# Attention with transposing DMAs for x and the weight units, and x's statistics on ScalarE

### Which function is being tuned?

```python
# x: (2, 2048, 512), context: (2, 77, 512), 16 heads of 32
q = shape(layernorm(x) @ Wq) * 32 ** -0.5
scores = q @ k.T + mask                      # 77 keys
x = x + tanh(g_xattn) * (softmax(scores) @ v @ Wo)
x = x + tanh(g_ffn) * ffn(layernorm(x))      # three products with FP4-quantised x, h and weights
# fp4 of a block of 16: scale = max|v| / 6; round v / scale to the grid; times scale
```

### Which lines change?

The weight unit and x are no longer transposed by TensorE through PSUM. ScalarE and VectorE split the row-major w_q and xn into halves (in zTh and zTl), and SyncE's queue transposes each half by DMA into Fh, Fl, xTh and xTl. x's sum and sum of squares come from two ScalarE passes with an accumulator, three tiles ahead, in place of `bn_stats` and `bn_aggr`; GpSimd makes mean, variance and rstd of them. VectorE makes x's low half between `normalise` and `q_low`. The order of SyncE's list is written out; the condition for a load is the old one.

```diff
 SyncE: the function load is as before
             def load(j, a):
                 sp.wait_ge(x_in[a], 16 * j)
                 sp.wait_ge(unit_in[a], 16 * j)
                 sp.wait_ge(w_x_done, 2 * j + a - 1)
                 load_x(j, a)
                 load_unit(2 * j + a, a)
-            with sp.Fori(1, PAIRS) as j:
-                load(j, 0)
-                load(j, 1)
+            def turn_weight(u):
+                sp.wait_ge(wT_hi, u + 1)
+                sp.dma_start_transpose(by_chunk(Fh[:, u * D:(u + 1) * D]), w_h).then_inc(w_turned, 16)
+                sp.wait_ge(wT_lo, u + 1)
+                sp.dma_start_transpose(by_chunk(Fl[:, u * D:(u + 1) * D]), w_l).then_inc(w_turned, 16)
+            def turn_x(t):
+                sp.wait_ge(q_ps, t)
+                sp.wait_ge(xT_hi, t + 1)
+                sp.dma_start_transpose(by_chunk(xTh[:]), x_h).then_inc(x_turned, 16)
+                sp.wait_ge(xT_lo, t + 1)
+                sp.dma_start_transpose(by_chunk(xTl[:]), x_l).then_inc(x_turned, 16)
+            load(1, 0)
+            for t in range(TILES):
+                if t + 3 < TILES:
+                    load((t + 3) // 2, (t + 3) % 2)
...
+                if t == 0:
+                    turn_x(2)
+                turn_weight(t)
+                if 0 < t < TILES - 2:
+                    turn_x(t + 2)
 GpSimd
+            def row_mean(t, a):
+                pool.wait_ge(x_summed, t - 1)
+                nc.gpsimd.tensor_tensor(neg_mean[:, a, :], x_sum[:, a, :], K["minus_share"][:], ALU.mult).then_inc(negated, 1)
+            def row_rstd(t, a):
+                pool.wait_ge(squares_summed, t - 1)
+                nc.gpsimd.tensor_tensor(var[:, a, :], square_sum[:, a, :], K["share"][:], ALU.mult).then_inc(var_done, 1)
...  var + eps, pow -0.5, shift = neg_mean * rstd: three more 128x1 operations
             def step(t, a, j):
-                if not isinstance(t, int) or t + 2 <= TILES:
-                    ln_rstd(t + 2, a)
+                norm = not isinstance(t, int) or t + 3 <= TILES
                 weight_divide(t + 1, 1 - a)
+                if norm:
+                    row_mean(t + 3, 1 - a)
                 pool.wait_ge(w_abs_done, t + 2)
+                if norm and not is_tile(t, 0):
+                    row_rstd(t + 3, 1 - a)
                 if past(t, 2):
                     residual(t - 2)
                 weight_round(t + 1, 1 - a)
 ScalarE
+            def row_sum(t, a, j):
+                if is_tile(t, TILES):
+                    act.wait_ge(x1_done, 1)
+                else:
+                    act.wait_ge(x_in[a], 16 * (j + 1))
+                act.wait_ge(xT_lo, t - 1)
+                nc.scalar.activation(xn[:, a, :], tile(t), ACT.Copy, accum_out=x_sum[:, a, :]).then_inc(x_summed, 1)
+            def row_square(t, a):
+                act.wait_ge(negated, t + 1)
+                nc.scalar.activation(squares[:], xn[:, a, :], ACT.Square, bias=neg_mean[:, a, :],
+                                     accum_out=square_sum[:, a, :]).then_inc(squares_summed, 1)
+            def weight_high(u):
+                act.wait_ge(w_q_done, u + 1)
+                if not is_tile(u, 0):
+                    act.wait_ge(w_turned, TURNED * u)
+                nc.scalar.activation(w_h, w_q[:], ACT.Copy).then_inc(wT_hi, 1)
             def step(t, a, j):
-                    weight_high(t, slot(a, W_JOB))
+                    weight_high(t)
+                    if ahead(t, 2):
+                        x_row_high(t + 2, a)
+                    if norm:
+                        row_sum(t + 3, 1 - a, j + 1 + a)
+                    weight_abs(t + 1)
                     exp(t, 0)
-                    weight_abs(t + 1)
-                    if not isinstance(t, int) or t + 2 <= TILES:
-                        ln_apply(t + 2, a)
+                    if norm:
+                        row_square(t + 3, 1 - a)
                     q_high(t + 1, 1 - a, slot(a, Q_JOB))
                     o_high(t - 1, slot(a, OT_JOB))
-                if ahead(t, 2):
-                    x_high(t + 2, slot(a, X_JOB))
                     p_high(t, 0)
+                    if norm:
+                        row_apply(t + 3, 1 - a)
                     exp(t, 1)
                     gate(t - 1, slot(a, WO_JOB))
                     p_high(t, 1)
 VectorE
             def step(t, a, j):
-                if stat:
-                    ln_stats(t + 2, a, j + 1)
                 weight_amax(t + 1, 1 - a, j + a)
                 weight_scale(t + 1)
-                if stat:
-                    ln_moments(t + 2, a)
                 weight_inverse(t + 1, 1 - a)
                 if not first:
                     p_low(t - 1, 1)
                 softmax_max(t, 0)
                 softmax_shift(t, 0)
                 if not first:
-                    weight_low(t, slot(a, W_JOB))
+                    weight_low(t)
                     sum_inverse(t - 1)
                     normalise(t - 1)
+                    if ahead(t, 2):
+                        x_row_low(t + 2, a)
                 q_low(t + 1, 1 - a, slot(a, Q_JOB))
...
                 softmax_max(t, 1)
-                if ahead(t, 2):
-                    x_low(t + 2, slot(a, X_JOB))
                 softmax_shift(t, 1)
 TensorE
                 score(t, a, 0, b)
-                pe.wait_ge(xT_lo, t + 2)
...
-                    weight_transpose(t, slot(a, W_JOB))
+                    pe.wait_ge(x_turned, TURNED * t)
                 project_q(slot(a, Q_JOB), range(0, GROUPS // 2))
...
                 score(t, a, 1, b)
-                if ahead(t, 2):
-                    pe.wait_ge(q_lo, t + 2)
-                    x_transpose(t + 2, a, slot(a, X_JOB))
                 p_transpose(t, 0)
```

More of the change, by code:

```diff
@@ L124, in build @@
             gates=sb("gates", [P, 2]), eps=sb("eps", [P, 1]), neg_half=sb("neg_half", [P, 1]),
+            share=sb("share", [P, 1]), minus_share=sb("minus_share", [P, 1]),
         )
@@ L130, in slot @@
 def slot(parity, job):
-    return (5 * parity + job) % 2
-W_JOB, Q_JOB, OT_JOB, X_JOB, WO_JOB = range(5)
+    return (3 * parity + job) % 2
+Q_JOB, OT_JOB, WO_JOB = range(3)
+TURNED = 2 * 16
 def attention(nc, A, K, sem):
@@ L158, in attention @@
             ("stats", 6), ("moments", 2), ("var_eps", 1), ("neg_mean", 1), ("rstd", 1), ("shift", 1)))
-        xn = sb("xn", [P, 2, D])
+        x_sum, square_sum, var = (sb(n, [P, 2, 1]) for n in ("x_sum", "square_sum", "var"))
+        xn, squares = sb("xn", [P, 2, D]), sb("x_squares", [P, D], BF16)
         xTh, xTl = sb("xTh", [P, KC * P], F16), sb("xTl", [P, KC * P], F16)
+        (x_h, w_h), (x_l, w_l) = ((K[n][:, 0, :], K[n][:, 1, :]) for n in ("zTh", "zTl"))
         qTh, qTl = sb("qTh", [P, 2, GROUPS * P], F16), sb("qTl", [P, 2, GROUPS * P], F16)
@@ L164, in attention @@
         E = sb("E", [P, 2, PADDED])
+        keep, hide = (E[:, i, 0:BATCH * KEYS].rearrange("p (b k) -> p b k", b=BATCH) for i in range(2))
         PTh, PTl = sb("PTh", [P, 2, PADDED], F16), sb("PTl", [P, 2, PADDED], F16)
@@ L223, in attention @@
             sem(n) for n in ("stats_done", "moments_done", "eps_added", "negated", "rstd_done", "shift_done", "xn_done"))
+        x_summed, squares_summed, var_done = sem("x_summed"), sem("squares_summed"), sem("var_done")
         xT_ps, xT_hi, xT_lo = sem("xT_ps"), sem("xT_hi"), sem("xT_lo")
@@ L234, in attention @@
         wT_ps, wT_hi, wT_lo = sem("wT_ps"), sem("wT_hi"), sem("wT_lo")
+        w_turned, x_turned = sem("w_turned"), sem("x_turned")
         L = {n: sem("last_" + n) for n in ("steps", "abs", "ps", "hi", "lo")}
@@ L285, in load, with by_chunk @@
                 load_unit(2 * j + a, a)
-            with sp.Fori(1, PAIRS) as j:
-                load(j, 0)
-                load(j, 1)
-            sp.wait_ge(w_x_done, TILES)
-            load_unit(LAST_UNIT, 1)
+            def by_chunk(ap):
+                return ap.rearrange("p (c n) -> p c n", n=P)
+            def turn_weight(u):
[13 more added lines that the diff above has]
+                    load((t + 3) // 2, (t + 3) % 2)
+                elif t + 3 == TILES:
+                    sp.wait_ge(w_x_done, TILES)
+                    load_unit(LAST_UNIT, 1)
+                if t == 0:
[3 more added lines that the diff above has]
+                    turn_x(t + 2)
+            sp.wait_ge(w_turned, TURNED * TILES)
         @block.gpsimd
@@ L296, in _ @@
             nc.gpsimd.memset(K["neg_half"][:], -0.5).then_inc(eps_set, 1)
+            nc.gpsimd.memset(K["share"][:], 1.0 / D).then_inc(eps_set, 1)
+            nc.gpsimd.memset(K["minus_share"][:], -1.0 / D).then_inc(eps_set, 1)
             nc.gpsimd.memset(Kh[:], 0.0).then_inc(zeroed, 1)
@@ L310, in ln_rstd @@
                 pool.wait_ge(negated, t + 1)
+                pool.wait_ge(rstd_done, t + 1)
+                nc.gpsimd.tensor_tensor(shift[:, a, :], neg_mean[:, a, :], rstd[:, a, :], ALU.mult).then_inc(shift_done, 1)
+            def row_mean(t, a):
```

(148 more changed lines are left out.)

12 lines of the change are left out of this document (removed).

### Where does the old version spend its time?

One profiled execution on the slowest core, in us unless ns is written; L12 is line 12 of the kernel. 1 busy time (PEld: TensorE's weight loads), 2 busy tenths in 40 slices (PEclk: granted clock), 3 DMA queues, 4 the chain that ended last, 5 costly groups with the idle time before them and its releaser, 6 DMA issues.

```text
span 1110.4 us, 21818 instructions
## 1 busy us (share of the span) xinstructions
PE 1059.3 (95%) x7632; PEld 629.3 (57%) x7632; DVE 915.5 (82%) x1653; ACT 486.6 (44%) x837; POOL 456.0 (41%) x594
## 2 busy tenths in 40 slices
PE   3799999999999978899999999999999999999998
PEld 3777878787878743344444444444444444444444
DVE  6788888888888867888888878888888887888867
ACT  5456666666666634333333433333333343333221
POOL 4457676767676733223323322322332332233120
PEclk9899999999999999999999999999999999999999
DMA  6111111111111000322332232232223223223213
GB/s 207 40 41 55 40 54 41 53 42 55 49 45 42 25 1 19 62 64 45 62 63 54 45 71 64 45 71 64 45 60 63 57 45 71 64 45 71 64 37 81
DMA packets 144209, 61.68 MB, mean 56 GB/s; under 512 B 128283, under 2 KB 130587, under 8 KB 144181
## 3 DMA queue, kind: packets, MB, share of 16 engines
q1 hardware_dynamic: 143461, 61.22, 22.8%
q10 hardware_dynamic: 720, 0.09, 0.1%
HBM read 21.71 MB, written 8.39 MB: 27 GB/s over the span
## 4 chain that ended last, share of the span: by engine, by line
PE 59%; DVE 1%; ACT 1%; POOL 1%; issue 0%; DMA 0%; SPq 0%; ACTq 0%; POOLq 0%; DVEq 0%
PE down_ps L1527 20%; PE gate_ps L1504 19%; PE up_ps L1504 19%; PE late_ps L1544 1%; DMA hTl<-h_l 0%; DVE h_neg L1343 0%; ACT squares L1189 0%; ACT z L1195 0%; DVE z_x L1299 0%; DVE h_x L1337 0%; POOL f_rstd L1133 0%; ACT h_h L1224 0%; ACT row L1185 0%; DVE z_amax L1285 0%; SPq L1087 0%
## 5 line engine op out<-in xcount | busy, mean ns | idle before, releaser
L1146 POOL TENSOR_TENSOR h_q<-h_neg,h_nscale 128x768 f32<-128x768 f32 (+1 forms) x62 | 99.9, 1611 | 323.6 <-DVE h_neg L1343 323.6
L1504 PE MATMUL gate_ps<-Fh,zTh 128*128 128x512 f16 (+1 forms) x384 | 139.5, 363 | 3.5 <-ACT silu L1212 2.3
L1504 PE MATMUL up_ps<-Fh,zTh 128*128 128x512 f16 (+1 forms) x384 | 139.5, 363 | 2.3 <-DVE h L1320 2.3
L1504 PE MATMUL up_ps<-Fl,zTh 128*128 128x512 f16 (+1 forms) x384 | 139.5, 363 | 0.0
L1504 PE MATMUL gate_ps<-Fl,zTh 128*128 128x512 f16 (+1 forms) x384 | 139.4, 363 | 0.0
L1504 PE MATMUL up_ps<-Fh,zTl 128*128 128x512 f16 (+1 forms) x384 | 139.4, 363 | 0.0
L1504 PE MATMUL gate_ps<-Fh,zTl 128*128 128x512 f16 (+1 forms) x384 | 139.3, 363 | 0.0
L1320 DVE SCALAR_TENSOR_TENSOR h<-up_ps,silu 128x512 f32<-128x512 f32 (+1 forms) x96 | 62.0, 646 | 88.3 <-PE up_ps L1504 87.4
L1527 PE MATMUL down_ps<-Fh,hTh 128*128 128x512 f16 x341 | 129.9, 381 | 3.5 <-DMA hTl<-h_l 3.5
L1212 ACT ACTIVATE silu<-gate_ps 128x512 f32<-128x512 f32 (+1 forms) x96 | 53.5, 558 | 178.5 <-PE gate_ps L1504 178.4
L1527 PE MATMUL down_ps<-Fl,hTh 128*128 128x512 f16 x341 | 129.8, 381 | 0.0
(11 more groups left out here) (213 smaller groups left out, 2728.0 us busy)
## 6 DMA issues: line engine op xcount, KB each, us to landing
w_raw<-in_units SPq DMA_DIRECT2D x33, 256.0 KB, 2.8
X<-in_x SPq DMA_DIRECT2D x32, 256.0 KB, 2.7
out_x<-X SPq DMA_DIRECT2D x32, 256.0 KB, 2.3
X<-in_Wk SPq DMA_DIRECT2D x2, 512.0 KB, 8.3
X<-in_Wq SPq DMA_DIRECT2D x2, 512.0 KB, 9.6
X<-in_Wv SPq DMA_DIRECT2D x1, 1024.0 KB, 10.7
X<-in_Wo SPq DMA_DIRECT2D x1, 1024.0 KB, 11.0
hTh<-h_h SPq DMA_TRANSPOSE x34, 3.6
```

Of the source, the lines that this page charges most:

```text
L1146: nc.gpsimd.tensor_tensor(blocks(h_q[:, halves[i]]), blocks(h_neg[:, halves[i]]), block_scalars(h_nscale[:, half_blocks[i]], half_blocks[i ...
L1504: last = nc.tensor.matmul(dst[:, 0:width(c)].rearrange("p (u n) -> p u n", n=P), x[:, a, at], w[:, units + first:units + first + count, k, :],
```

### What were the times without the change?

| | |
|---|---|
| median of 3 runs | 1112.1 us (1110.08 to 1113.2) |
| profiled execution, its span | 1112.26 us, 1110.4 us |
| attention's steps, 40 to 434 us: PE, DVE, ACT, POOL busy | 372.3, 330.2, 231.5, 249.0 us |
| between two divisions of a weight unit (235.79, 246.85 and 257.89 us) | 11.1 us |
| FFN, 455 to 1110 us: PE busy | 652.2 of 655 us |
| granted TensorE clock, 40 to 434 us | 0.98 |

### What was expected?

A loop through SyncE's load, ScalarE and GpSimd was to bound attention: 1.3 + 2.7 + 2.8 + 1.3 + 5.8 plus 0.3 made 14.2 us a step against 11.1. Some 28 steps added 87 us, less about 2: 1197 us, range 1168 to 1226.

### Did it help?

The kernel now needs 7.8% more time.

| | before | after |
|---|---|---|
| median | 1111.53 us (4 runs) | 1198.83 us (4 runs, 1195.19 lowest) |
| ratio, 95% interval | | 1.0776 (1.0752 to 1.0799) |
| span of the profiled execution | 1110.4 us | 1193.4 us |
| first to last division of a weight unit | 364.3 us | 446.6 us |
| middle 27 gaps between divisions, mean | 11.07 us | 13.81 us |

One of the four executions took 1562.29 us at a granted clock of 0.66; the ratio leaves it out, and the median of the other three is 1198.07 us.

The account below looks back on a forecast made before the run.

Parts of the forecast that it names:

- From the division to the load's issue, 1.3 us: In attention's step, GpSimd's division of unit t+1 starts 1.3 us before SyncE issues the load of x's tile t+3.
- From the issue to the landing, 2.7 us: The load of x's tile t+3 on SyncE's queue takes 2.7 us to land.
- Four ScalarE passes of 0.7 us, 2.8 us: After landing, ScalarE's sum, absolute value, exp and squares take about 0.7 us each, 2.8 us, before GpSimd goes on.
- GpSimd's rstd, 1.3 us, and its residual and four rounding passes, 5.8 us: GpSimd, after the squares, makes rstd in 1.3 us, then residual and rounding in 5.8 us, before dividing the next unit.
- The sum, 14.2 us a step against 11.1: The loop through SyncE, ScalarE and GpSimd takes 14.2 us per attention step, handoffs included, against 11.1 before.
- The 0.3 us added for handoffs: An allowance of 0.3 us a step for handoffs, added to the loop's other terms to reach 14.2 us.
- 28 x 3.1 = 87 us: Some 28 attention steps contain such a load and each grows by 3.1 us, 87 us more in all.
- The last steps give back about 2 us: Attention's last steps, which have no such load, become cheaper by about 2 us.
- TensorE idle some 4 us of each step, mostly behind ScalarE's exp: TensorE should stand idle some 4 us of each attention step, mostly waiting for ScalarE's exp.
- TensorE's transposes and VectorE's statistics do not set the step: Work taken from TensorE and VectorE was expected not to set attention's step any more, as a longer loop does.
- 0.49 us for w_q's transposes: TensorE's saving per 11.1 us step from dropping w_q's four transposes, 0.49 us, with about as much for x's.
- The way to the other side: Tile there when ScalarE asks, GpSimd overlapping: VectorE's chain sets 10.2 us a step, about 1084 us; faster had chance 0.08.

### Why was the prediction right in its loop and wrong in its last term?

The main cause of the measured 87 us: in step t ScalarE sums tile t+3 of x, but SyncE loads that tile only when GpSimd has divided unit t+1 in the same step, and GpSimd waits for ScalarE's sums before it can finish that unit and divide the next one. The load so became part of the loop that sets each step. With x's loads issued one tile earlier and nothing else changed the kernel took 1115.65 us in place of 1198, and the step fell from 13.8 to 10.9 us. The prediction named this loop and priced it term by term; it also took the end of attention to be slightly cheaper, and there it failed: a wait late in SyncE's list cost 11 us more. With both put right the kernel took 1105.22 us, against 1112.08 for the kernel before beside it.

- **From the division to the load's issue, 1.3 us.** Measured 1.15.
- **From the issue to the landing, 2.7 us.** ScalarE's sum followed the issue by 2.8 us in the mean, between 2.6 and 3.5. The median landing was 2.6 us.
- **Four ScalarE passes of 0.7 us, 2.8 us.** From the start of the sum to GpSimd's first use of the squares, handoff included, 2.7 us: the starts of these passes are only 0.5 to 0.6 us apart.
- **GpSimd's rstd, 1.3 us, and its residual and four rounding passes, 5.8 us.** Measured 1.3 to 1.4, and 5.8 to the next division.
- **The sum, 14.2 us a step against 11.1.** Measured 13.8 against 11.1. The 0.3 us added for handoffs had no place: the measured distances between starts, 1.15 + 2.8 + 2.7 + 1.35 + 5.8, hold every handoff and make 13.8 us by themselves. So 28 x 3.1 = 87 us was too much; the middle 27 steps lost 74 us.
- **"The last steps give back about 2 us"**: this step failed. The last gap between divisions grew from 11.35 to 22.05 us. Near the end of SyncE's list a wait for all 32 divisions stood ahead of the transposes of tile 31, so these went out at 455 us and not in the step before, and TensorE waited 8.4 us for them. With that wait alone moved behind the transposes, the kernel took 1186.64 us, 11 us less. The wait stands in the list right behind the last load, under the dots of the diff, and the prediction did not follow the list to its end. That the predicted 1197 us lies so near to 1198.83 is luck: this miss and the oversized step offset each other.
- **TensorE idle some 4 us of each step, mostly behind ScalarE's exp.** It was idle 58.8 of the 300 us from 100 to 400 us, 2.7 us a step, and first behind VectorE's low halves: over 22 steps its output projection waited 35.6 us for o's low half, its loads of weights 40.3 us for q's, and the probabilities' transposes 20.8 us for exp.
- **TensorE's transposes and VectorE's statistics do not set the step.** Right for the changed kernel: with the statistics moved and TensorE's transposes kept it took 1194.36 us, 14.0 us a step. But they did not set the step before the change either, as far as the runs show. With the DMA transposes alone, and the statistics on VectorE, the kernel took 1123.18 us at 11.11 us a step. The prediction counted 0.49 us for w_q's transposes, which is the time of their weight loads, and as much for x's; TensorE's busy time fell by some 0.6 us a step, from 97.8% between 200 and 300 us to 92.3%, and the step did not get shorter. By the waits, a loop of VectorE and ScalarE set it in both kernels: VectorE waited 1.0 us a step for ScalarE's high half of q. No run loosened that loop, and a pass of VectorE in it that got 0.3 us longer may hide a part of the gain.
- **The way to the other side: VectorE's chain sets 10.2 us a step, 1084 us.** With x's loads one tile earlier and the late wait moved too, it was 10.9 us and 1105.22 us. VectorE's chain was not the next limit. ScalarE's passes and GpSimd's rstd, residual and rounding form a loop of their own: from w_q's high half through six passes of ScalarE to GpSimd 3.7 us, rstd 1.3, residual and rounding to the next high half 5.8, together 10.9 us. In the changed kernel the way to the load's issue and the load itself, 1.15 + 2.8 us, stand in the place of the first two of those passes, 1.0 us, which makes 13.8.

The Trainium skill's page DMA: Bandwidth & Descriptors, Rules for kernel authors, says to issue a DMA early, compute, and wait on its semaphore late, so that its fixed setup cost overlaps. The runs agree: the step is 2.9 us longer with the load in one place of the list, where it lands after 2.6 us, than with it one tile earlier, where it takes 3.1 us and ScalarE does not wait for it.

### What carries over to other kernels?

When an operation moves a stage ahead, follow its input back to the instruction that issues the load, and ask whether that issue waits for something later in the same loop: add up such a loop by distances between starts, and add nothing for handoffs again. In an ordered DMA list every wait holds back all that stands behind it, the one-off waits at the end included; read the list to its last line. Work taken from the busiest engine shortens a step only if that engine is in the loop that sets it, so look for the loop before the busy times.

### What did the runs show of the hardware?

- **The granted clock fell where TensorE had gaps.** In the changed kernel, by stretches: us, busy us of PE, PEld, DVE, ACT and POOL, PEclk, DMA share, GB/s.

```profile
100.00:200.00 100.00, 77.28 (x843) 58.32 (x840) 71.13 (x117) 59.88 (x115) 56.17 (x83) 0.97 0.31 77
200.00:300.00 100.00, 78.93 (x818) 57.23 (x819) 71.28 (x117) 57.51 (x107) 57.73 (x80) 0.93 0.34 74
300.00:400.00 100.00, 84.95 (x874) 62.26 (x873) 72.11 (x119) 58.36 (x109) 58.18 (x81) 0.90 0.29 74
```

  Between 200 and 300 us the kernel before had a granted clock of 1.00 with TensorE busy for 97.8 us, and the changed kernel with x's loads one tile earlier 1.00 with 92.5 us. The two levels are 1.2 and 2.4 GHz, so 0.90 is mostly the upper with some of the lower. TensorE's busy time rose from 77 to 85 us of 100 at the same length of step, as the same matmuls took longer. The output projection comes right behind such gaps; its matmuls between 200 and 300 us took 467 ns in the mean, against 379 before:

```profile
L1009 PE MATMUL ring<-Woh,oTh 128*128 128x512 f16 x30 | 14.0, 467 | 14.7 <-DVE oTl L787 14.7
```

  The step did not grow with it: it was 13.8 us at 0.97 as at 0.90, as TensorE was not in the loop.
- **VectorE and GpSimd slowed each other.** x's low half reads two SBUF tensors. In the kernel with the DMA transposes alone it started while one rounding pass of GpSimd ran and was still running when the next one started. On VectorE and on GpSimd:

```profile
249.92 1.03 DVE L701 SCALAR_TENSOR_TENSOR zTl<-xn,zTh 128x512 f16<-128x512 f32 x1
```

```profile
249.13 1.26 POOL L368 TENSOR_TENSOR w_x<-w_abs,w_x 128x512 f32<-128x512 f32 x1
250.47 1.60 POOL L370 TENSOR_TENSOR w_x<-w_x,w_abs 128x512 f32<-128x512 f32 x1
```

  In the changed kernel, where x's low half does not meet these passes, it took 0.68 us and GpSimd's second pass 1.27, each in the median. So VectorE lost 0.35 us, having started 0.47 us before the end of GpSimd's first pass, and GpSimd's second pass lost 0.33 us, having started 0.48 us before VectorE's end. In the steps where VectorE started only 0.39 us before that end, it lost 0.25 us. The Trainium skill's page SBUF — State Buffer, section SBUF: two separate sides, says that the two engines share a port pair, that a VectorE operation with two SBUF inputs needs it against a GpSimd operation that reads SBUF, and that whichever starts second is blocked until the other's instruction is through. The trace agrees in this place: each lost most of what was left of the other's instruction.
- **An SBUF to SBUF DMA transpose of 128x512 fp16**, in the changed kernel: those of x landed 2.4 and 2.5 us after their issue in the median. Those of the weight unit, listed right behind the two loads, landed after 3.3 us (Fh) and 2.6 us (Fl). Most took 1.2 to 1.3 us of the queue's time each. With four of them and two loads in a step of 10.9 us, the medians were the same to within 0.1 us, at a DMA share of 0.44.
